# Half of the transfers of the first attention's turned maxima issued by ScalarE

## The diff under test

ScalarE issues the two transfers of each group that go to the upper half of the stack (rows 64 and up), right behind its own copy to NMT, after waiting on the copy's semaphore; SyncE issues the two for the lower half. The transfers, their sizes, the semaphore that counts them (64 for all four) and the order of all other work are the same.

```diff
+        def maxima_rows(g, r, b):
+
+            return (QS[64 * b + MROW + r:64 * b + MROW + r + 1, GH // 2 * (g % NG):GH // 2 * (g % NG + 1), g // NG * TH:(g // NG + 1) * TH],
+                    NMT[GH * r + GH // 2 * b:GH * r + GH // 2 * (b + 1), g % 2, :])
+
@@ sync
                 sp.wait_ge(S["nmT_ready"], g + 1)
                 for r in range(2):
-                    for b in range(2):
-                        sp.dma_start(QS[64 * b + MROW + r:64 * b + MROW + r + 1, GH // 2 * (g % NG):GH // 2 * (g % NG + 1), g // NG * TH:(g // NG + 1) * TH],
-                                     NMT[GH * r + GH // 2 * b:GH * r + GH // 2 * (b + 1), g % 2, :]).then_inc(nm_in[g], 16)
+                    sp.dma_start(*maxima_rows(g, r, 0)).then_inc(nm_in[g], 16)
@@ scalar
                     act.wait_ge(nm_in[g - 2], 64)
                 act.wait_ge(S["nmT_ps"], g + 1)
                 nc.scalar.copy(NMT[:, g % 2, :], bank[7][0:8, 0:TH // 2].bitcast(BF16)).then_inc(S["nmT_ready"], 1)
+                act.wait_ge(S["nmT_ready"], g + 1)
+                for r in range(2):
+                    act.dma_start(*maxima_rows(g, r, 1)).then_inc(nm_in[g], 16)
```

## The program it belongs to

```python
h = _layernorm(x, axis=-1) * (1 + ca) + sa
qkv = h @ W_qkv_v.T @ W_qkv_u.T
scores = jnp.einsum('bhtd,bhsd->bhts', q, k) * scale
attn = jax.nn.softmax(scores.astype(jnp.float32), axis=-1).astype(q.dtype)
y = jnp.einsum('bhts,bhsd->bhtd', attn, v)
```

## The kernel as it stood

| | before |
|---|---|
| time, median of 3 runs | 278.97 us |
| the profiled execution's own time | 280.46 us |
| its span on the slowest core, and on all cores | 278.4 us (275.0 to 278.4) |
| TensorE, VectorE, ScalarE, GpSimd busy | 84%, 78%, 50%, 39% of the span |
| the four engines busy from 52 to 58 us | 5.34, 5.59, 5.01, 0.00 of 6.00 us |
| transfers NMT to QS | 32, of 1.0 KB, 31.7 to 78.1 us, all issued by SyncE |
| mean granted TensorE clock, slowest core | 0.953 |

### Its profile

One profiled execution on the slowest core, in us unless ns is written; L12 is line 12 of the kernel. 1 busy time (PEld: TensorE's weight loads), 2 busy tenths in 40 slices (PEclk: granted clock), 3 DMA queues, 4 the chain that ended last, 5 costly groups with the idle time before them and its releaser, 6 DMA issues.

```text
span 278.4 us, 5533 instructions; the slowest of 8 cores (275.0 to 278.4 us)
## 1 busy us (share of the span) xinstructions
PE 232.7 (84%) x2103; PEld 161.9 (58%) x2103; DVE 218.5 (78%) x490; ACT 139.6 (50%) x268; POOL 107.9 (39%) x107
## 2 busy tenths in 40 slices
PE   1879979989896887528859969999987999899993
PEld 0433433333343573215638757878676989789992
DVE  6887767899987699989989797778886676567554
ACT  2437756788874646523545546454532252442320
POOL 5714171000011002588988888787775000100000
PEclk9999968999998999957997999999999999999998
DMA  5999900000000000000000000000000000000000
GB/s 108 246 200 186 308 28 1 4 1 3 3 1 0 4 1 0 0 0 1 2 0 2 0 4 2 0 2 2 0 2 2 2 5 0 0 2 19 0 0 21
DMA packets 9961, 8.10 MB, mean 29 GB/s; under 512 B 3600, under 2 KB 8784, under 8 KB 9936
## 3 DMA queue, kind: packets, MB, share of 16 engines
q1 hardware_dynamic: 9504, 7.74, 11.5%
q10 hardware_dynamic: 432, 0.02, 0.1%
HBM read 7.46 MB, written 0.26 MB: 28 GB/s over the span
## 4 chain that ended last, share of the span: by engine, by line
PE 50%; DVE 26%; issue 7%; POOL 7%; ACT 6%; DMA 2%; SPq 1%; ACTq 0%; DVEq 0%
PE bank L1052 44%; DVE left L956 3%; DVE left L939 3%; DVE fsum L932 2%; DVE fmin L925 2%; POOL left L537 2%; POOL left L528 2%; POOL left L530 2%; DVE right L759 2%; ACT right L625 2%; PE bank L1297 2%; DVE xn L795 1%; DMA left<-in_L_attn_W_o_u 1%; DVE fmax L926 1%; DVE right L747 1%
## 5 line engine op out<-in xcount | busy, mean ns | idle before, releaser
L1052 PE MATMUL bank<-right 128*32 128x256 f32 (+3 forms) x496 | 53.9, 371 | 6.8 <-DMA right<-NMT 2.2
L831 DVE TENSOR_REDUCE NM<-bank 128x1 f32<-128x512 f32 x64 | 40.7, 683 | 9.4 <-PE bank L1052 9.3
L1052 PEld LDWEIGHTS bank<-right 128*32 128x32 f32 (+2 forms) x496 | 20.3, 105 | 36.6 <-issue 11.8
L625 ACT ACTIVATE right<-bank 128x512 f32<-128x512 f32 x64 | 34.6, 595 | 10.3 <-PE bank L1052 10.2
L537 POOL TENSOR_TENSOR left<-left,frec 128x1024 f32<-128x1024 f32 x16 | 30.6, 1910 | 4.8 <-DVE frec L933 4.7
L669 ACT ACTIVATE left<-left 128x1024 f32<-128x1024 f32 x16 | 16.9, 1057 | 29.8 <-POOL left L530 29.8
L1052 PE MATMUL bank<-right,w 128*128 128x256 f32 x128 | 30.6, 382 | 0.3 <-DVE right L1018 0.3
L1052 PE MATMUL bank<-left,right 128*32 128x128 f32 x672 | 21.7, 275 | 5.4 <-DVE left L939 5.3
L710 ACT ACTIVATE right<-bank 128x256 f32<-128x256 f32 x32 | 12.2, 384 | 26.5 <-PE bank L1052 21.7
L1018 DVE TENSOR_TENSOR right<-right,bank 128x256 f32<-128x256 f32 x32 | 13.3, 420 | 15.3 <-ACT right L710 15.1
L1052 PEld LDWEIGHTS bank<-left,right 128*32 128x32 f32 x672 | 17.4, 110 | 13.4 <-DVE left L939 10.4
(11 more groups left out here) (209 smaller groups left out, 433.4 us busy)
## 6 DMA issues: line engine op xcount, KB each, us to landing
w<-in_L_ffn_W SPq DMA_DIRECT2D x2, 1024.0 KB, 11.9
left<-in_L_attn_Wq SPq DMA_DIRECT2D x1, 512.0 KB, 6.1
left<-in_L_attn_Wk SPq DMA_DIRECT2D x1, 512.0 KB, 7.0
wv<-in_L_attn_Wv SPq DMA_DIRECT2D x1, 512.0 KB, 5.2
wo<-in_L_attn_Wo SPq DMA_DIRECT2D x8, 64.0 KB, 4.8
right<-NMT SPq DMA_DIRECT2D x32, 1.0 KB
left<-in_L_wmod SPq DMA_DIRECT2D x1, 384.0 KB, 7.6
xin<-in_L_attn_x SPq DMA_DIRECT2D x1, 256.0 KB, 4.1
```

Source lines behind the costliest of these rows:

```text
L625: nc.scalar.activation(PT[:, 2 * (q % 2):2 * (q % 2) + 2, x, :], bank[3 + p % 3][:, :].rearrange("p (c t) -> p c t", c=2), ACT.Exp, scale= ...
L831: nc.vector.tensor_reduce(NM[:, i, h:h + 1], bank[u % 3][:, :], AX.X, ALU.max, negate=True).then_inc(S["s1_red"], 1)
L1052: return nc.tensor.matmul(o, l, r, start=start, stop=stop)
```

## Expected

VectorE was busiest, but a copy-to-copy chain through three engines bound the 5.97 us period. Holds of 5 x 1.15 = 5.8 us, 0.8 and 0.5, less about 1.0, net about +6, a little off for slack: 284.6 us, range 281.2 to 287.4.

## On the chip

The edit cost 5.4% of the run time.

| | before | after |
|---|---|---|
| median time | 279.12 us (278.11 to 279.94, 4 runs) | 294.88 us (292.76 to 295.50, 4 runs) |
| ratio after / before | | 1.054, 95% interval 1.050 to 1.058 |
| time and span of the profiled execution | 280.46 and 278.4 us | 294.41 and 292.6 us |
| spans of the cores | 275.0 to 278.4 us | 288.0 to 292.6 us |
| TensorE, VectorE, ScalarE busy | 232.7, 218.5, 139.6 us | 240.7, 218.6, 139.8 us |

The times of whole kernels are medians of runs in the chip's faster state: one run with the spare transfers (313.28 us) and one of the kernel before (287.06 us), in which some cores showed a clearly lower clock, are left out.

A forecast was written before the change was run, and what follows sets the result against it.

The forecast's parts named there:

- regime: Between 46 and 76 us: one 5.97 us period per group, copy to copy, its chain closing through three engines; groups 2 to 6.
- the sum: Whole kernel: groups 2 to 6 5.8 us, group 1 0.8, group 7 0.5, less about 1.0; net about +6, little off.
- the size of one hold: ScalarE behind its copy, each group: 0.15 us wait plus two issues of 0.45 to 0.56, 1.05 to 1.27, say 1.15.
- The 0.15 us between the exponentials' end and the pv: Pv at 53.85 us: ScalarE's two exponentials end at 53.70, 0.15 us ahead, so ScalarE is nearly on the chain.
- the groups at the ends: Group 1, at granted clock 0.66, perhaps 0.8 us; group 7, where TensorE has other work, perhaps 0.5; group 0 no term.
- the gain: TensorE's 2.2 us of waits for these transfers, in two places: last issue 1.1 us earlier, about 1.0 goes, part taken back.
- The rival to the other side: ScalarE's 1.0 us idle per period swallows the issues, transfer waits shrink: 277.5 us; chances: over 1% faster 0.04, within 1% 0.16.

## Looking back

### Why the prediction was wrong

**The main cause.** ScalarE's two issues stand right behind its copy to NMT and right ahead of the two exponentials on which the next pv (the product of the exponentials with the values) waits, on a chain copy, exponentials, pv, row maximum, pv, copy that closes through three engines. On core 0 the next exponential starts 1.38 us after the copy's end (two issues of 0.57 and 0.71 us), where before it started 0.09 us ahead of that end. So the period from one group's copy to the next (a group is four heads and 256 queries; they are counted from 0) is 7.45 us and not 5.97. With two spare transfers issued in this place, which nothing needs, and all needed ones issued by SyncE, the kernel took 293.36 us against 279.51. With ScalarE issuing the needed ones two exponentials later (in all groups but the first) it took 280.26 against 280.30. So the 16 issues cost 14 to 16 us behind the copy, and nothing that stands out of the interval of 0.7 us with 14 of them moved.

**Right: direction, mechanism and regime.** The prediction said that an issue blocks ScalarE's instruction stream, that the hold lands on the pv, the scores and the next copy, and that each of groups 2 to 6 pays it again. The trace after has this chain, with the two issues as links. The Trainium skill, DMA: Bandwidth & Descriptors, section "Issuing engines are not separate DMA queues", says that issuing on several engines saves only the sequencer time of starting the transfers, usually small beside the transfer itself. By that rule the change had little to win, and no run here shows that gain alone; what the trace adds is what the same time costs on an engine that stands on the chain.

**What the sum missed.** It had 5.8 us for groups 2 to 6 and 0.3 us for the rest, and a little was taken off: 5.6 us. Measured were 15.8. At a granted clock of 1.00 the eight groups lost, in their order, 0.8, 0.7, 1.8, 1.55 and four times 1.5 us, together 10.8 us: 7.8 in groups 2 to 6 and 3.0 in the others (core 0 of the changed kernel; group 1 on core 5 with the spare transfers). The remaining 5 us, an estimate by difference, go with stretches at a lower clock, for which the sum had no term.

**Wrong: the size of one hold.** It was put at 1.05 to 1.27 us, taken as 1.15, from SyncE's 0.558 us for this transfer, ScalarE's 0.45 us for its early ones, and 0.15 us for the wait on its own copy. It measured 1.48. ScalarE's own issues of this transfer took 0.57 and about 0.7 us, longer than the 0.45 us of the transfers from memory. The wait on its own copy shows as 0.02 us. And the exponentials lost the 0.09 us by which they had overlapped the copy. The 0.15 us between the exponentials' end and the pv were no slack either: after the change the pv waits for these exponentials alone and still starts 0.14 us behind them (64.94 to 65.08 us). Groups 2 and 3 lost a little more, 1.8 and 1.55 us, and why wasn't looked at.

**Wrong: the groups at the ends.** For groups 0, 1 and 7 the sum had nothing, 0.8 and 0.5 us, less 1.0 for shorter waits on the transfers, so 0.3 us. At a clock of 1.00 they lost 0.8, 0.7 and 1.5 us. The 0.8 for group 1 was about right. Group 0 had none in the sum, though its issues stand ahead of the stack copies that pace TensorE before `s2` starts. Group 7 was thought covered by TensorE's other work; from its copy to the later copy of the turned output core 0 took 15.35 us and not 13.86, a whole hold. With ScalarE issuing in these three groups alone the kernel took 284.04 us against 279.51, 4.5 us more; by difference 1.5 us of that go with a lowered clock. With one issue in place of two, 284.26 us, groups 0 and 1 lost nothing.

**Not settled: the gain.** The 2.2 us in which TensorE waited for the transfers did go. Groups 0 and 1 lost 1.5 us where two whole holds are 3.0, so 1.5 us at most came off, against 1.0 in the sum. That the waits for the transfers are the slack behind it is argued from the sizes and wasn't isolated.

**Missing: the clock.** On core 0 the stage of these eight groups ends 12.9 us later: the 10.8 us of the holds, and about 2 us in groups 1 and 5, which had a lowered clock. Group 5 of core 0 took 8.63 us where group 4 took 7.45, at a granted clock of 0.72 from 70 to 76 us; before, all cores kept 1.00 from 46 to 82 us. Core 3, the slowest, had more of it. Windows of core 3, and last the same piece of the program on core 0 at 1.00 (stretch, length, TensorE, its loads, VectorE, ScalarE, GpSimd busy, then the granted clock):

```profile
46.00:52.00 6.00, 4.28 (x48) 1.60 (x44) 4.04 (x8) 3.60 (x8) 0.00 (x0) 0.95 0.01 2
52.00:58.00 6.00, 5.54 (x46) 2.01 (x42) 4.70 (x11) 2.91 (x6) 0.00 (x0) 0.76 0.01 3
...
76.00:82.00 6.00, 4.28 (x45) 1.89 (x49) 5.15 (x12) 4.37 (x10) 0.00 (x0) 1.00 0.00 1
82.00:88.00 6.00, 5.74 (x44) 2.04 (x36) 4.28 (x7) 3.11 (x7) 0.00 (x0) 0.51 0.01 3
88.00:94.00 6.00, 5.56 (x32) 2.51 (x32) 2.09 (x4) 2.45 (x5) 0.00 (x0) 0.50 0.00 1
...
85.88:91.88 6.00, 4.49 (x41) 2.36 (x39) 4.36 (x10) 3.35 (x7) 0.00 (x0) 1.00 0.00 1
```

At 0.50 to 0.51 TensorE is at the lower of its two levels, 1.2 GHz: it is busy for 5.56 us with 32 matmuls, where core 0, at 1.00, did 41 in 4.49 us. The stretches follow ones in which it waited: 4.28 us busy of 6.00, against 5.3 in the kernel before. From 36 to 49 us the clock was below 1.00 on three cores before, on five with one issue a group, on six with the issues two exponentials later (group 0 as in the change), and on all eight in every other run. That the waits bring the drops is read from this order and wasn't isolated; a drop came without them too, on three cores. It makes core 3 end 4.6 us after core 0, and the metric is the slowest core. Behind the stage every core took 187.3 to 187.4 us after the change. Before it four cores took as long and the others 188.1 to 189.0, core 0 among them, which is why its span grew by 11.2 us only; this wasn't followed further.

**The rival to the other side** held that ScalarE's 1.0 us of idle time in a period would swallow the issues. In the place of the change it does not. Two exponentials later it does: the engine ran on queued exponentials during the first issue, and two gaps, 0.71 us together before and after, took the rest.

### What to carry to other kernels

Before a transfer is given to a computing engine, find the instruction that will stand behind the issue and ask who waits for it: the price is the whole issue, 0.6 to 0.7 us here, each time round, if that instruction is on the chain, even at a busy share of 50%. Put issues behind work already queued for the engine, not behind a wait on its own last result, which leaves it empty. When a hold is repeated through a pipeline, count it for every round, the first and last too, and take off only the slack that a row shows there: here the first two rounds hid one issue of 0.6 us and half of two, and the last hid nothing.

### What the runs showed of the hardware

- An issue on ScalarE blocks its instruction stream and not its datapath. Behind a wait on its own copy the two issues left the engine idle for 1.38 us; behind two exponentials the first issue overlapped them, and 0.3 us of the second stood behind them.
- The second of two issues in a row on ScalarE took longer than the first, 0.70 to 0.77 against 0.56 to 0.59 us in groups 1 to 7 of core 0, and 0.66 against 0.57 with exponentials ahead; in group 0 it was the first that took long, 1.28 against 0.57 us. SyncE's median for the same transfers is 0.558 us.
- GpSimd took 0.518 us (median) for each of these issues, and its transfers landed 1.6 us (median) after issue. The Trainium skill, DMA: Bandwidth & Descriptors, section "Anatomy of one DMA — SWDGE (gpsimd) path", puts the fixed cost of such a transfer at about 2.0 us; this trace is a little under it for 1 KB.
